# Low-rank feed-forward: the contraction to rank 64 in two column halves

### What is the reference?

```python
def _L3_ffn_ref(x, U1, V1, b1, U2, V2, b2):
    D_MODEL, D_FF, RANK = (256, 1024, 64)
    P = jnp.einsum('bsd,dr->bsr', x, U1)
    H = jax.nn.gelu(jnp.einsum('bsr,rf->bsf', P, V1) + b1)
    Q = jnp.einsum('bsf,fr->bsr', H, U2)
    return jnp.einsum('bsr,rd->bsd', Q, V2) + b2
...
x = x + _L3_ffn_ref(_layernorm(x, axis=-1), L3_ffn_U1, L3_ffn_V1, L3_ffn_b1, L3_ffn_U2, L3_ffn_V2, L3_ffn_b2)
```

### Which lines change?

The eight tiles of the contraction alternate between columns 0 to 63 and 64 to 127 of the array, so that even tiles add up on partitions 0 to 63 of the bank and odd tiles on partitions 64 to 127. The copy out of PSUM takes all 128 partitions, and the output projection contracts over 128 rows, with V2 held twice, which adds the two partial results. (The weights of 64 rows were already stored twice, so what is loaded stays the same.)

```diff
-    q5 = [area(f"q5_{n}", [RK, TOK], 2304 + n * LOW_LANE) for n in range(2)]
+    q5 = [area(f"q5_{n}", [P, TOK], 2304 + n * LOW_LANE) for n in range(2)]
...
                 for m in range(KI):
                     pe.wait_ge(*ACTS(f"h{m // 4}{1}"))
-                    last = nc.tensor.matmul(bk[2][0:RK, 0:TOK], u2[:, m, :], h5[lane][:, m, :], start=m == 0, stop=m == KI - 1)
+                    rows = slice(RK * (m % 2), RK * (m % 2) + RK)
+                    last = nc.tensor.matmul(bk[2][rows, 0:TOK], u2[:, m, :], h5[lane][:, m, :], start=m < 2, stop=m >= KI - 2)
                 last.then_inc(*done("q"))
                 yield
                 pe.wait_ge(*DVE("q"))
                 for b in range(BC):
-                    last = nc.tensor.matmul(bk[3][:, b * D:(b + 1) * D], q5[lane][:, b * P:(b + 1) * P], FW("v2")[0:RK, :], start=True, stop=True)
+                    last = nc.tensor.matmul(bk[3][:, b * D:(b + 1) * D], q5[lane][:, b * P:(b + 1) * P], FW("v2"), start=True, stop=True)
...
-                V.tensor_copy(q5[lane][:], bk[2][0:RK, 0:TOK]).then_inc(*done("q"))
+                V.tensor_copy(q5[lane][:], bk[2][:, 0:TOK]).then_inc(*done("q"))
...
-                               v2=a(p + "V2"), b2=all_rows(a(p + "b2"))))
+                               v2=twice(a(p + "V2")), b2=all_rows(a(p + "b2"))))
```

### Where does the old version spend its time?

The page is one execution under the profiler, slowest core; times in us unless marked ns, Lnnn a source line. Parts: engine busy times, 40 slices in busy tenths (PEclk is TensorE's granted clock), DMA queues, the critical chain, the costliest instruction groups (busy, mean ns, idle before and its releaser), DMA issues.

```text
span 2114.6 us, 32429 instructions
## 1 busy us (share of the span) xinstructions
PE 1724.2 (82%) x11948; PEld 1295.4 (61%) x11948; DVE 1046.7 (50%) x2925; ACT 719.2 (34%) x2330; POOL 510.2 (24%) x477
## 2 busy tenths in 40 slices
PE   6899999998656799955768886467889888898988
PEld 4677677776445655534646554335677677677865
DVE  3664555564433222266542222656777777766432
ACT  2334333334213322221113332224434443433445
POOL 1212222222100000024367776101221222111110
PEclk9999999999867799976879998559999999999999
DMA  6000000000113000030029998400000000000000
GB/s 239 26 6 6 6 6 1 6 1 1 42 41 105 1 2 2 2 98 21 10 50 252 246 251 181 179 18 11 13 11 18 9 11 18 9 1 3 4 11 30
DMA packets 71082, 103.08 MB, mean 49 GB/s; under 512 B 13472, under 2 KB 59424, under 8 KB 69920
## 3 DMA queue, kind: packets, MB, share of 16 engines
q1 hardware_dynamic: 58368, 84.18, 12.1%
q0 software_dynamic: 12576, 17.05, 4.5%
HBM read 83.77 MB, written 17.43 MB: 48 GB/s over the span
## 4 chain that ended last, share of the span: by engine, by line
PE 60%; DVE 18%; issue 6%; DMA 6%; ACT 5%; POOL 4%; ACTq 0%; DVEq 0%; SPq 0%; POOLq 0%
PE bank L548 4%; PE bank L1148 3%; DMA space<-normalised_rows,idx_all 3%; PE bank L1153 3%; PE bank L541 3%; PE bank L2130 3%; PE bank L2035 2%; PE bank L2083 2%; PE bank L1502 2%; PE bank L656 2%; PE bank L556 2%; PE bank L630 2%; PE bank L1124 1%; PE bank L2092 1%; PE bank L1516 1%
## 5 line engine op out<-in xcount | busy, mean ns | idle before, releaser
L2340 POOL TENSOR_TENSOR space<-space 128x512 f32<-128x512 f32 x64 | 66.5, 1039 | 319.4 <-DVE space L2616 319.4
L2262 ACT ACTIVATE space<-space 128x128 f32<-128x128 f32 x256 | 99.3, 391 | 113.0 <-DVE space L2612 112.9
L813 POOL TENSOR_TENSOR space<-space 128x512 f32<-128x512 f32 x64 | 69.0, 1083 | 234.2 <-DVE space L916 233.9
L733 ACT ACTIVATE space<-bank,space 128x128 f32<-128x128 f32 x256 | 90.0, 379 | 97.1 <-DVE space L910 97.1
L1610 POOL DMA_INDIRECT routed_sum<-space,idx_all x64 | 101.3, 1583 | 35.8 <-DMA routed_sum<-space,idx_all 24.8
L1148 PEld LDWEIGHTS bank<-space,w_even 128*64 128x64 f32 x2048 | 70.1, 138 | 56.0 <-DVE space L1286 55.2
L1502 PE MATMUL bank<-space 128*128 128x384 f32 x256 | 99.6, 514 | 0.0
L1286 DVE TENSOR_TENSOR space<-space 128x16 f32<-128x16 f32 x254 | 37.1, 176 | 120.6 <-ACT space L1227 120.6
L1761 DVE COPY space<-bank 128x128 f32<-128x128 f32 x64 | 18.7, 293 | 150.4 <-PE bank L1509 150.4
L1148 PE MATMUL bank<-space,w_even 128*64 128x16 f32 x2048 | 82.6, 212 | 0.0
L1153 PE MATMUL bank<-zrow 128*128 128x512 bf16 x254 | 76.5, 385 | 0.0
(11 more groups left out here) (395 smaller groups left out, 4208.3 us busy)
## 6 DMA issues: line engine op xcount, KB each, us to landing
space<-in_w_gate_up SPq DMA_DIRECT2D x32, 768.0 KB, 5.4
space<-in_w_down SPq DMA_DIRECT2D x32, 256.0 KB, 6.0
ctxT<-in_ctxT SPq DMA_DIRECT2D x24, 256.0 KB, 2.9
w_even<-in_w_mqa SPq DMA_DIRECT2D x1, 5380.0 KB, 20.2
routed_sum<-zrow SPq DMA_DIRECT2D x2, 2176.0 KB, 11.6
space<-in_w_down SPq DMA_DIRECT2D x32, 128.0 KB, 6.5
space<-routed_sum SPq DMA_DIRECT2D x16, 256.0 KB, 5.8
w_odd<-in_w_spike SPq DMA_DIRECT2D x1, 3253.0 KB, 18.9
```

The costliest lines, as they stand in the source:

```text
L733: last = nc.scalar.activation(prob[:, t % 4, j, :], SC[par][:, j * P:(j + 1) * P], ACT.Exp, bias=sm[:, 0, t % 4, j:j + 1], accum_out=sm[:, ...
L2262: last = nc.scalar.activation(prob4[:, t % 4, j, :], masked[:, t % 2, j, :], ACT.Exp, bias=sm4[:, 0, t % 4, j:j + 1], accum_out=sm4[:, 1, ...
```

### What were the times without the change?

| | before |
|---|---|
| median of 3 runs | 2115.81 us |
| the profiled execution | 2116.35 us, span 2114.6 us |
| PE (TensorE matmul) busy | 1724.2 us (82%) |
| DVE (VectorE) busy | 1046.7 us (50%) |
| ACT (ScalarE) busy | 719.2 us (34%) |
| chain that ended last: PE, DVE | 60%, 18% of the span |
| granted TensorE clock, 2042 to 2115 us | 0.97 |

### What did the forecast say?

The prediction took TensorE to set the pace in the last stage: 2.5 us saved per pass, four passes, 10 us off 2115.8 gave 2105.8 us. It predicted 2106 us, 8 in 10 between 2098 and 2115.

### What happened to the run time?

New time over old: 0.9948, so faster.

| | before | after |
|---|---|---|
| median of 20 runs, us | 2117.95 (2107.43 to 2125.66) | 2108.69 (2099.14 to 2114.12) |
| ratio to before | | 0.9948, 95% interval 0.9932 to 0.9965 |
| span of the profiled execution, us | 2114.6 | 2108.6 |
| PE busy, us | 1724.2 | 1698.3 |

The ratio of 0.9948 is a gain of 11.0 us of 2117.95, with an interval from 7.4 to 14.4 us; the two medians themselves differ by 9.3 us. The 25.9 us less of PE busy time are not all the change's: the contraction's records account for 13.7 us of them (29.3 us before, 15.6 after), and another line, L1153, shows 9.9 us less because 43 of its 254 matmul records are missing from the profile of after (its weight loads are 254 in both).

The account below looks back on a forecast made before the run.

Parts of the forecast that it names:

- The saving and the level: Whole kernel: four passes of the last stage save 10 us of 2115.8, giving 2105.8 us.
- The pace taken from another stage: Last stage's contraction: alternating column halves, as in attention line L2123, halve 0.216 to 0.108 us per record, saving 2.5 of 5.39.
- What the first eight records are worth: Contraction records ahead of the 24: they shrink but end in the 0.87 us wait on ScalarE, so worth nothing.
- Nothing added: Last stage's copy and projection: going from 64 to 128 partitions with the same number of columns adds nothing.
- The next wait: Next pass's ScalarE normalisation ends at 2090.12, transposes move to about 2090.8: no new wait, by only 0.7 us.
- The rival: Last stage's contraction: accumulating halves wait for each other, unlike L2123's single products; time stays 2116 us; no separate chance given.

### Why was the prediction right?

- **The main cause.** The contraction to rank 64 uses 64 of the array's 128 columns. Once its tiles were spread over both column halves, the halves worked beside each other: the 24 records of a pass that stand on the path that sets the end went from 5.39 to 2.81 us (0.216 to 0.108 us per record), and each of the four passes of the last stage from 17.4 to 14.8 us. That makes 4 x 2.57 = 10.3 us; the ratio of the runs says 11.0 (7.4 to 14.4). With two alternating accumulations that stayed in the same 64 columns (one of the two sums left out of the output), the records kept 5.39 us and the kernel its time (ratio 1.0009, 0.9979 to 1.0039): the second half of the columns makes the gain, and not the second accumulation.
- **The saving and the level.** The forecast took 10 us off 2115.8 us, the median of three runs, and gave 2106 us. The saving was 10.3 us by the stage; the 20 runs before have a median of 2117.95 us, 2.1 us above the base of the forecast, and those after one of 2108.69 us.
- **The pace taken from another stage.** The forecast read the halved pace from an attention line, where 16 records on alternate halves take as long as 8 transposes over all columns, and took 0.108 us per record. The measured pace is 0.108, and 2.5 us saved per group of 24 came out as 2.58. The Trainium skill, "TensorEngine Tiling (Array Packing)", section "Key Properties", says that different tiles of the array can load weights and multiply in parallel; the trace agrees for two column halves, matmuls as above and weight loads too: 24 of them spanned 4.94 us before and 2.36 after, though one still takes 0.137 us, which makes 3.28 us for 24 in a row.
- **What the first eight records are worth.** The forecast called the eight contraction records ahead of the 24 worth nothing, as they end in a wait for ScalarE's activations. They shrank by 0.86 us and the wait grew by 0.86.
- **Nothing added.** The forecast put the wider copy and projection at no cost. The copy on 128 instead of 64 partitions took 0.42 us both times, and the projection over 128 instead of 64 rows 1.99 us both times.
- **The next wait.** The forecast left 0.7 us between the end of ScalarE's normalisation and the transposes. After, the normalisation ends at 2072.42 + 2.08 = 2074.50 and the transposes start at 2075.00: 0.5 us. The margin was a little smaller than forecast, and it held.
- **The rival.** The forecast's way to no gain was that accumulating halves would wait for each other, unlike the single products of the attention line. It didn't happen: the change accumulates in both halves, and the pace per record halved.
- **What was not asked.** The forecast spoke of alternating halves, and whether the records must alternate was open. With blocks of two tiles (four records in a row on one half) the 24 records took 2.86 us, near the 2.81 of alternating; with blocks of four tiles they took 3.78 us and the kernel 2110.92 us (ratio 0.9973, 0.9951 to 0.9995). In blocks of four, 16 of the 24 fall on one half, which is busy throughout, and 16 x 0.216 + 0.2 = 3.66 us are nearly all of the 3.78. So an even share of the records that end on the path is what counts here; what a longer run on one half would cost at an even share was not tried.

### What carries over to other kernels?

The matmuls with 64 stationary columns left half of the array idle here: 24 records took 5.39 us on one half and 2.81 us on two. Where the next step contracts over those 64 outputs anyway, the accumulation can be split over both column halves, and the two sums are added by doubling the rows of the next contraction and of its weights. Here that had no price: that next contraction, the output projection, took 1.99 us over 64 and over 128 rows, and the copy between 0.42 us on 64 and on 128 partitions. Price it by the records that end on the path, and not by all of them: here 24 of each pass's 32 counted, and the gain on the other eight only lengthened a wait. Share those records evenly between the halves.

### What did the runs show of the hardware?

- TensorE doesn't hold a record back for the one ahead of it if they are on different column halves, even when several others on the busy half stand between. With runs of four records per half the 24 take 2.86 us, near the full pace. With runs of eight, the other half joins only after four of the eight: in four stretches, three of 0.86 us and a last one, 4, 8, 8 and 4 records begin. What sets that distance was not tried.
- The transposes start 1.83 us after the start of the projection when that is over 128 rows (2073.17 to 2075.00), and 1.92 us when it is over 64 rows (2091.39 to 2093.31). The weight loads of the transposes show an idle time of 0.33 us behind the 64-row projection and none behind the 128-row one, which is shaped like them:

```profile
2093.31 0.85 PEld L284 LDWEIGHTS bank<-ident,xn 128*128 128x128 f32 x8 [0.33 <-issue]
```

```profile
2074.79 1.01 PEld L284 LDWEIGHTS bank<-ident,xn 128*128 128x128 f32 x8
```

  The first line is of before, the second of after. The Trainium skill, "TensorEngine Tiling (Array Packing)", section "Key Properties", says that a change of tiling mode drains the engine; these rows fit that. The 0.09 us are lost again at once, as the projection to rank 64 that follows, which waits for VectorE's copy, starts 1.77 us after the transposes and not 1.67.
- In the profiled execution of the changed kernel the granted clock fell to 0.50, the lower level, for some 10 us in a stretch of unchanged work, behind 5 us of which TensorE was busy for 2.70. In that of the kernel before it stayed at 1.00, behind 2.79 us busy of 5, and in that of the variant with blocks of four tiles too, behind 2.68. That is about 5 us between two profiles that no edit made. A gain of half a per cent is better read from the stage than from the difference of two spans.
